# Two image quads convolved group by group, and the engines' lists reordered, in a fused convolution, gate and Strassen feed-forward kernel

**Profile.** One profiled execution on the slowest core, in us unless ns is written; L12 is line 12 of the kernel. 1 busy time (PEld: TensorE's weight loads), 2 busy tenths in 40 slices (PEclk: granted clock), 3 DMA queues, 4 the chain that ended last, 5 costly groups with the idle time before them and its releaser, 6 DMA issues.

```text
span 170.6 us, 2659 instructions; the slowest of 8 cores (167.1 to 170.6 us)
## 1 busy us (share of the span) xinstructions
PE 158.7 (93%) x762; PEld 129.9 (76%) x762; DVE 115.6 (68%) x221; ACT 65.0 (38%) x124; POOL 0.9 (1%) x8
## 2 busy tenths in 40 slices
PE   6996499999999998998899949999999999999993
PEld 5542399889888987895788838888888888888893
DVE  0179983955658599689999999999639873331121
ACT  3139754834333454479331447845000360000000
POOL 2000000000000000000000000000000000000000
PEclk9999957999999999999999995999999999999999
DMA  4999999942122000059270000003630422111111
GB/s 110 212 300 338 327 267 381 320 102 62 45 66 73 6 0 0 0 109 300 91 215 4 0 2 0 0 4 127 241 125 0 185 78 75 73 74 73 63 62 65
DMA packets 8926, 19.50 MB, mean 114 GB/s; under 512 B 1248, under 2 KB 2016, under 8 KB 8288
## 3 DMA queue, kind: packets, MB, share of 16 engines
q1 hardware_dynamic: 8624, 19.29, 36.2%
q10 hardware_dynamic: 288, 0.04, 0.2%
HBM read 15.13 MB, written 4.19 MB: 113 GB/s over the span
## 4 chain that ended last, share of the span: by engine, by line
PE 57%; DVE 20%; issue 9%; ACT 5%; DMA 4%; SPq 2%; DVEq 1%; ACTq 0%
PE ps_y L434 18%; PE ps_x L434 10%; PE ps_y L422 8%; PE ps_y L442 7%; PE ps_x L442 6%; PE ps_x L404 5%; DMA x_raw<-x_conv 4%; DVE y_raw L823 3%; DVE b_lo L845 2%; DVE a_lo L831 2%; DVE y_raw L903 1%; DVE w_raw L858 1%; ACT x_hi L588 1%; DVE t L864 1%; DVE a_lo L850 1%
## 5 line engine op out<-in xcount | busy, mean ns | idle before, releaser
L434 PE MATMUL ps_y<-b_hi,a_hi 128*128 128x512 f32 x64 | 25.1, 392 | 0.8 <-ACT res L616 0.8
L434 PE MATMUL ps_y<-b_hi,a_lo 128*128 128x512 f32 x64 | 25.1, 391 | 0.0
L434 PE MATMUL ps_y<-b_lo,a_hi 128*128 128x512 f32 x64 | 25.0, 391 | 0.0
L649 ACT ACTIVATE b_hi<-w_raw 128x512 fp32r<-128x512 f32 x24 | 13.1, 621 | 20.5 <-PE ps_y L434 17.5
L611 ACT ACTIVATE a_hi<-y_raw 128x512 fp32r<-128x512 f32 x16 | 10.0, 626 | 26.6 <-DVE y_raw L823 26.6
L907 DVE TENSOR_TENSOR res<-ps_x,res 128x512 f32<-128x512 f32 x15 | 10.3, 693 | 13.8 <-PE ps_x L442 10.6
L434 PE MATMUL ps_x<-b_lo,a_hi 128*128 128x512 f32 x44 | 17.7, 403 | 0.6 <-DVE b_lo L845 0.6
L434 PE MATMUL ps_x<-b_hi,a_hi 128*128 128x512 f32 x44 | 17.9, 407 | 0.0
L907 DVE TENSOR_TENSOR res<-ps_y,res 128x512 f32<-128x512 f32 x16 | 11.0, 690 | 9.8 <-PE ps_y L442 9.4
L434 PE MATMUL ps_x<-b_hi,a_lo 128*128 128x512 f32 x44 | 17.5, 398 | 0.0
L802 DVE TENSOR_TENSOR x_lo<-x_raw,x_hi 128x516 fp32r<-128x516 f32 x12 | 8.3, 688 | 12.2 <-ACT x_hi L588 12.2
(11 more groups left out here) (98 smaller groups left out, 267.1 us busy)
## 6 DMA issues: line engine op xcount, KB each, us to landing
x_raw<-x_conv SPq DMA_DIRECT2D x16, 258.0 KB, 6.5
w_raw<-w_main SPq DMA_DIRECT2D x4, 1024.0 KB, 12.9
res<-x_rows SPq DMA_DIRECT2D x16, 256.0 KB, 5.7
out_rows<-res SPq DMA_DIRECT2D x15, 256.0 KB, 2.0
ws_raw<-w_side SPq DMA_DIRECT2D x2, 504.0 KB, 9.3
lw_raw<-w_lora SPq DMA_DIRECT2D x1, 896.0 KB, 5.9
toep_raw<-toep SPq DMA_DIRECT2D x4, 128.0 KB, 5.7
out_rows<-res SPq DMA_DIRECT2D x2, 128.0 KB, 1.7
```

Source lines behind the costliest of these rows:

```text
L434: last = nc.tensor.matmul(bank, a[:, slot, step, :], b[:, matrix % 2, step, :], start=(start and step == 0 and i == 0), stop=(stop and ste ...
L649: nc.scalar.activation(b_hi[:, m % 2, step, :], b_raw(m, step), ACT.Copy).then_inc(b_hi_ready, 1)
```

**Timings so far.**

- time, median of 3 runs: 172.24 us (171.91 to 172.27)
- time of the profiled execution: 172.13 us
- its span, slowest core: 170.6 us (cores: 167.1 to 170.6)
- TensorE busy: 158.7 us (93%), 762 matmuls
- VectorE busy: 115.6 us (68%), 221 instructions
- ScalarE busy: 65.0 us (38%), 124 instructions
- moved by DMA: 19.50 MB, mean 114 GB/s

**Computes.**

```python
def _L0_cond_ref(x, c, weight, c_weight, bias):      # x (128, 64, 1024), 9 taps, 4 groups
    out = lax.conv_general_dilated(x, weight, window_strides=(1,), padding=[(4, 4)],
                                   dimension_numbers=('NCH', 'OIH', 'NCH'), feature_group_count=4)
    return out + einsum('nd,od->no', c, c_weight)[:, :, None] + bias[None, :, None]

def _L0_ffn_ref(x, base_W, gate_W, lora_A, lora_B):  # 28 experts, rank 8, top 2
    xf = x.reshape(B * S, D_in)
    base = xf @ base_W.T
    logits = xf @ gate_W.T
    top_vals, top_idx = lax.top_k(logits, 2)
    top_probs = softmax(top_vals)
    gate_full = zeros((N, 28)).at[arange(N)[:, None], top_idx].add(top_probs)
    h = einsum('nd,erd->ner', xf, lora_A) * (gate_full * 2.0)[:, :, None]
    return (base + einsum('ner,eor->no', h, lora_B)).reshape(B, S, -1)

x = x + _L0_ffn_ref(_L0_cond_ref(x, cond_128, ...), ...)
```

**Change tried.** Quads 0 and 1 are convolved group by group (chunk order (0,0), (1,0), (0,1), (1,1), ...), quads 2 and 3 quad by quad. Side products follow in the order of tiles 0, 2, 1, 3, 4 to 7. The Toeplitz blocks are split in the order 2, 3, 0, 1, and block 0 is loaded on ScalarE's queue. There are six raw x buffers in place of five; the expanded condition weights share room with y_b; fside comes in one DMA with the condition. The lists of all engines are reordered, and gate and hidden splits are placed one at a time.

```diff
-X_RAW = 5
+X_RAW = 6
+ORDER = ([(q, g) for g in range(GROUPS) for q in range(2)]
+         + [(q, g) for q in range(2, QUADS) for g in range(GROUPS)])
+TOEP_ORDER = (2, 3, 0, 1)
+SIDE_ORDER = (0, 2, 1, 3, 4, 5, 6, 7)
...
 @block.sync
-            for g in range(GROUPS):
-                load_x(g)
-                load_toep(g)
+            load_x(0)
+            load_x(1)
+            load_toep(1)
+            load_x(2)
+            load_x(3)
+            load_toep(2)
             load_x(4)
+            load_x(5)
             load_side(0)
             load_side(1)
-            load_x(5)
             load_w(B11)
+            load_toep(3)
             load_x(6)
...
 @block.tensor
             def side(tile):
-                products = [(a, b, step) for a, b in ((a_hi, ws_hi), (a_hi, ws_lo), (a_lo, ws_hi)) for step in range(KSTEPS)]
+                per_piece = SIDE_STEPS if tile == 0 else KSTEPS
+                products = [(a, b, at + step) for at in range(0, KSTEPS, per_piece)
+                            for a, b in ((a_hi, ws_hi), (a_lo, ws_hi), (a_hi, ws_lo)) for step in range(per_piece)]
...
             convolve(0)
             make_bias()
-            for chunk in range(1, 5):
+            for chunk in range(1, 6):
                 convolve(chunk)
             side(0)
-            convolve(5)
-            side(1)
+            side(2)
             product1(0)
             convolve(6)
+            product1(1)
+            convolve(7)
             product2(0)
-            convolve(7)
-            for quad in (1, 2):
-                side(2 * quad)
-                product1(quad)
-                convolve(4 + GROUPS * quad)
-                product2(quad)
-                convolve(5 + GROUPS * quad)
-                side(2 * quad + 1)
-                convolve(6 + GROUPS * quad)
-                convolve(7 + GROUPS * quad)
+            side(1)
+            convolve(8)
+            product2(1)
+            convolve(9)
+            side(3)
+            convolve(10)
+            side(4)
+            convolve(11)
+            product1(2)
+            convolve(12)
+            product2(2)
+            convolve(13)
+            side(5)
+            convolve(14)
             side(6)
             product1(3)
+            convolve(15)
             product2(3)
             side(7)
...
                 product7(quad)
-                if quad == 0:
+                if quad == 1:
                     transpose_g(1)
...
 @block.scalar
+            act.dma_start(toep_raw[:, 0, :], toep[0]).then_inc(toep_in[0], 16)
             act.dma_start(cond_sb[:, :], cond_both).then_inc(cond_in, 16)
-            act.dma_start(fside_sb[:, :], fside).then_inc(fside_in, 16)
...
-            split_toep(0)
-            split_toep(1)
             seed_bias(2)
             seed_bias(3)
+            split_toep(2)
+            seed_bias(4)
             split_x(4)
-            split_toep(2)
             split_y(0)
-            seed_bias(4)
+            split_x(5)
+            seed_bias(5)
             split_y(1)
-            seed_bias(5)
+            split_ws(0)
+            split_y(2)
+            split_ws(1)
...
 @block.vector
-            split_toep(0)
+            split_toep(2)
             split_x(4)
             split_y(0)
             transpose_y(2)
+            split_x(5)
             split_y(1)
-            split_toep(1)
-            transpose_y(3)
-            split_y(2)
             split_ws(0)
+            split_y(2)
+            split_ws(1)
+            transpose_y(3)
+            transpose_y(4)
+            split_b(M_B11, 0)
             split_y(3)
...
```

More of the change, by code:

```diff
@@ L105, in build_program @@
         side_sb = sb("side_sb", [P, TILES, SIDE])
-        with nc.sbuf_tensor("y_b", [P, UNSEEDED, BANK], F32) as y_b:
+        with nc.sbuf_tensor("y_b", [P, UNSEEDED, BANK], F32) as y_b, \
+                nc.sbuf_tensor("condw_rep", [COND, GROUPS, PH, GC], F32) as condw_rep:
             pass
@@ L230, in build_program, with group_of, tile_of, chunks_until @@
         c21_added = sem("c21_added")
+        def group_of(chunk):
+            return ORDER[chunk][1]
+        def tile_of(chunk):
+            return 2 * ORDER[chunk][0] + ORDER[chunk][1] // PAIR
+        def chunks_until(tile):
+            return 1 + max(chunk for chunk in range(CHUNKS) if tile_of(chunk) == tile)
+        def toeps_until(group):
+            return TOEP_ORDER.index(group) + 1
+        def sides_until(tile):
+            return SIDE_ORDER.index(tile) + 1
+        def side_bank(tile):
+            return ps_y[:, SIDE_ORDER.index(tile) % 2, 0:SIDE]
+        def bias_of(chunk):
+            at = ORDER[chunk][0] * QUAD
+            return bias[:, group_of(chunk), at:at + QUAD].unsqueeze(2).to_broadcast([P, QUAD, BLOCKS])
         def conv_bank(chunk):
@@ L238, in y_of @@
         def y_of(t, chunk):
-            half = chunk % PAIR
+            half = group_of(chunk) % PAIR
             return t[:, :, half * CHUNK_TOKENS:(half + 1) * CHUNK_TOKENS]
@@ L285, in load_x @@
                     sp.wait_ge(conv_done, chunk - X_RAW + 1)
-                sp.dma_start(x_raw[:, chunk % X_RAW, :], x_conv[chunk]).then_inc(x_in[chunk % X_RAW], 16)
+                sp.dma_start(x_raw[:, chunk % X_RAW, :], x_conv[ORDER[chunk][0] * GROUPS + group_of(chunk)]).then_inc(x_in[chunk % X_RAW], 16)
             def load_side(piece):
@@ L380, in convolve @@
             def convolve(chunk):
-                group = chunk % GROUPS
+                group = group_of(chunk)
                 start = chunk < UNSEEDED
@@ L393, in convolve @@
                     return
-                if chunk < UNSPLIT + GROUPS:
-                    pe.wait_ge(toep_hi_ready, group + 1)
+                pe.wait_ge(toep_hi_ready, toeps_until(group))
                 pe.wait_ge(x_hi_ready, chunk - UNSPLIT + 1)
@@ L399, in convolve @@
                 for i, (w, v, slot, h) in enumerate(products):
-                    if w is toep_lo and h == 0 and chunk < UNSPLIT + GROUPS:
-                        pe.wait_ge(toep_lo_ready, group + 1)
+                    if w is toep_lo and h == 0:
+                        pe.wait_ge(toep_lo_ready, toeps_until(group))
                     if v is x_lo and h == 0:
@@ L420, in side @@
                     if a is a_lo and step == 0:
-                        pe.wait_ge(y_lo_ready, PAIR * (tile + 1))
-                    last = nc.tensor.matmul(ps_y[:, tile % 2, 0:SIDE], y_slot(a, tile)[:, step, :], b[:, step, :],
+                        pe.wait_ge(y_lo_ready, chunks_until(tile))
+                    last = nc.tensor.matmul(side_bank(tile), y_slot(a, tile)[:, step, :], b[:, step, :],
                                             start=(i == 0), stop=(i == len(products) - 1))
@@ L596, in seed_bias @@
                     act.wait_ge(y_transposed, chunk - CONV_BANKS + 1)
[L597 to L600, removed]
+                nc.scalar.activation(conv_bank(chunk).rearrange("p (n b) -> p n b", n=QUAD), bias_of(chunk), ACT.Copy).then_inc(seeded, 1)
             def split_y(chunk):
-                tile = chunk // PAIR
+                tile = tile_of(chunk)
                 act.wait_ge(y_transposed, chunk + 1)
[L605 to L608, removed]
+                if tile >= Y_TILES and group_of(chunk) % PAIR == 0:
+                    user = tile - Y_TILES
+                    if user % 2 == 0:
+                        act.wait_ge(p2_done, user // 2 + 1)
                     else:
-                        act.wait_ge(side_done, before + 1)
+                        act.wait_ge(side_done, sides_until(user))
                 nc.scalar.activation(y_of(y_slot(a_hi, tile), chunk), y_of(y_raw[:, tile, :, :], chunk), ACT.Copy
@@ L671, in exp_gate, with take_g @@
                 nc.scalar.activation(ed[:, :], diff[:, :], ACT.Exp).then_inc(exp_ready, 1)
-            def take_g(batch):
+            def take_g(batch, k):
                 act.wait_ge(g_transposed, batch + 1)
-                for k in range(2):
-                    nc.scalar.activation(g_hi[0:HALF, k, batch * BANK:(batch + 1) * BANK], gate_bank(batch, k), ACT.Copy
-                                         ).then_inc(g_hi_ready, 1)
+                nc.scalar.activation(g_hi[0:HALF, k, batch * BANK:(batch + 1) * BANK], gate_bank(batch, k), ACT.Copy
+                                     ).then_inc(g_hi_ready, 1)
             def split_lw(cols, k):
@@ L718, in _ @@
             copy_p1(0)
+            split_y(5)
+            split_x(8)
+            seed_bias(8)
             split_y(6)
+            split_toep(0)
+            split_x(9)
             seed_bias(9)
-            split_x(8)
+            copy_p1(1)
+            split_toep(1)
+            copy_side(2)
+            seed_bias(10)
             split_y(7)
[L723 to L727, removed]
             seed_bias(11)
@@ L729, in _ @@
             split_x(10)
+            copy_side(1)
+            split_x(11)
+            split_y(8)
+            seed_bias(12)
+            split_x(12)
             split_y(9)
```

(275 more changed lines are left out.)

66 lines of the change are left out of this document (27 added, 39 removed).

**Effect.** The edit saved 7.0% of the run time.

The changed kernel takes 160.12 us (median of 4 runs, 159.43 to 160.66) against 172.19 us for the kernel before: ratio 0.930, 95% interval 0.9257 to 0.9342.

A forecast was written before the change was run, and what follows sets the result against it. The prediction took TensorE to bound the kernel, busy 158.7 us of 170.6 us, with only idle stretches and slow clock to win. It summed 172.2 - 3.8 - 2.2 + 0.4 = 166.6 us, range 164.0 to 170.0 us.

The forecast's parts named there:

- the early part: Early TensorE waits for ws_hi and ws_lo and the slow clock behind them: 3.8 us gained of 6 us possible.
- the middle: VectorE tight, TensorE waiting 2.2 us for gh: sums taken forward and a later second gate transpose gain 2.2 us.
- new waits at splits of y behind the moved sums: Small new waits of split y behind sums taken forward into earlier holes: 0.4 us given back.
- The forecast's way to a slower kernel: VectorE behind between 25 and 80 us, late x_lo or a_lo: eight 1 us stops give 174.5 us; chance of slower 0.08.

**Why the forecast was half of the gain.**

The main cause of the 12.1 us is the order of the work in the lists of VectorE and ScalarE: it ends TensorE's waits, and with them the slow clock behind them. With the operand sums t3, t4, s3 and s4 and the tails of the two lists put back, and the new chunk order kept, the kernel took 167.19 us in place of 160.12 us, so they are worth about 7 us (7.1 by these medians, 6.6 without the execution of 169.37 us). With the old chunk order put back and the lists from chunk 7 on kept new, it took 161.56 us, so the chunk order is worth about 1.4 us. About 5 us of the gain come from the early part: chunk order, first side product by halves, early lists, order of the loads. The runs don't split these further, beyond the first side product by halves, which alone in the old kernel gave 2.1 us.

Point by point:

- The forecast said that TensorE bounds the kernel, and that only its idle time and its slow clock can be won. That held. Waits fell by 6.6 us, and the busy time of the same 762 matmuls by 6.2 us, from 158.7 to 152.5 us.
- For the early part the forecast counted 3.8 us out of about 6, since VectorE's list looked dense when the second side product wants its operands. This term was mis-sized. The gain up to the first product 1 was 6.0 us (29.6 to 23.6 us): all that was on offer. After 18.2 us TensorE waits for nothing, so the second side product found its operands. A busy engine is no wait by itself; the question is whether its results come later than they are wanted. One reading was wrong besides: the forecast had all four Toeplitz splits wanted by chunks 4 and 5, where chunks 4 to 7 want one each. In the lists they did stand in the way: ahead of the second half of the side weights, three on VectorE and all four on ScalarE.
- For the middle the forecast counted 2.2 us, the one wait of TensorE for gh (the gated hidden values that the second gate transpose reads). This term was mis-sized most. Between the first product 1 and the first low-rank product the change gained 6.7 us. The term left out the slow clock behind that wait (the 8 transposes at 1.65 us against 0.87, 36 matmuls at 9.22 us against 8.18: 1.8 us on the slowest core), though the same forecast had counted the slow clock of the early part. It left out three small waits as well, of 0.8, 0.6 and 0.5 us, for the copy of product 1, for b_lo and for x_lo.
- The forecast gave back 0.4 us for new waits at splits of y behind the moved sums. None came: the two new waits, 0.8 and 0.5 us, stand before 18.2 us. The forecast had the mechanism only in part. It saw that sums go into earlier holes of VectorE, but not what made the holes: VectorE stood 12.2 us at x_lo for x_hi, since ScalarE had its splits of x behind splits of y for which it stood 26.6 us. The new ScalarE list takes the splits of x ahead, VectorE's wait for x_hi goes to 0.0 us, and its busy time between 24 and 64 us rises from 26.5 to 38.6 us without a wait on TensorE's side. That this order of the splits is what makes room for the sums is read from the traces; no run changes it alone.
- The forecast's way to a slower kernel was that VectorE falls behind between 25 and 80 us and late operands stop TensorE. It came in another kernel: with the sums taken forward in the old lists and the gate transpose one product later, the time was 176.49 us, with a wait of 3.4 us for x_hi at 56.8 us. Another wait of that run, 2.9 us, came from the place of one copy in its own list. The price that the forecast gave this way, eight stops of 1 us, comes to 174.6 us and not 174.5, and has no term for the slow clock that it names.
- The left-out terms are 2.2 us early, 1.8 us of clock, 1.9 us of small waits and 0.4 us not given back: 6.3 us. In the spans of the profiled executions 7.2 us were missed (12.8 us against 5.6), in the medians 6.5 us. The other 0.9 us of the span would fit what a wait costs beyond its recorded length, by the estimate of 0.24 us for each.

A short wait can cost twice. In the kernel before, the granted clock was 0.50 of full speed between 21.4 and 25.5 us, the lower of its two levels (1.2 and 2.4 GHz), behind waits of 1.0, 0.7 and 1.4 us close together; and it fell on two of eight cores behind the single wait of 2.2 us. With the first side product by halves, and nothing else, the convolution behind it took 1.40 us in place of 2.56, and that kernel took 170.27 us. The Trainium skill, "TensorE: Matmul & The Clock Gate", Part 1, says that the throttled state is the default and that activity releases it. This trace agrees in so far as the clock comes back while TensorE works on: at 26.4 us eight side matmuls take 1.49 us, and the next eight 1.10 us. In the changed kernel it stays at full level in all 40 slices.

The single parts don't add. The gate transpose one product later took the old kernel from 172.4 to 169.8 us, and is worth nothing in the new one (160.33 us with it put back), since there gh is ready at 86.7 us, 4 us before the earlier place would want it.

**What to carry to other kernels.**

Where engines work through lists in order, look for the two that wait for each other: an engine with idle time ahead of one operation, and in the list of the engine that it waits for, what stands ahead of the operation that releases it. A good order to try is to take loads and splits that depend on no result ahead of those that do, and only then to move work into the holes; with the sums moved and the splits left, the kernel lost 4.1 us here, part of it by the place of one copy. When you size a wait of TensorE, ask for slow matmuls behind it, at every wait and not only at the first, and add the small waits up: four under 1 us were 2.6 us here.

**What was not expected of the hardware.**

The slow clock behind one and the same wait isn't the same on all cores. Behind the wait of 2.2 us for gh, the 36 matmuls took 9.22 us on core 2 and 9.33 us on core 6, and between 8.18 and 8.22 us on the other six. Early on it is as uneven: between 15 and 31 us the granted clock was 0.79 on five cores, 0.89 on two and 1.00 on core 6, though core 6 had the same waits for the side weights (1.7 and 1.4 us). With the first side product by halves, the same wait for gh was followed by the slow clock on five cores in place of two. As the metric is the slowest core, a core that meets both falls sets the time: core 2, with a span of 170.6 us, is the only one that did, and the next slowest core had 169.6 us. The median span of a die was 168.6 and 168.2 us.
